# Neighbour lists handled and stored in four groups inside the projection's loop

### What is the reference?

```python
xn = _layernorm(x, axis=-1)
msg_2_1 = features @ W2_1 + b2_1          # features = xn
msg_2_2 = features @ W2_2 + b2_2
...
msg_vect = jax.nn.relu(msg_in[rows] + msg_out[cols])
return jnp.zeros_like(msg_out).at[rows].add(msg_vect)
...
x = x + _L0_gnn_ref(xn, src, dst, ...) + _L0_mix_ref(xn[None], ...)[0]
x = x + _L0_ffn_ref(_layernorm(x, axis=-1)[None], ...)[0]
```

### What was edited?

The 49 blocks are cut into four groups of 13, 12, 12 and 12, each with a semaphore of its own for its gathers. At loop steps 18, 25, 32 and 39 VectorE waits for one group, and masks two blocks a step from there. Eight steps behind each of these, SyncE stores that group's part of `nbl` from within its loop of row stores. ScalarE's store and its wait for it are gone.

```diff
+    GROUP = (0, 13, 25, 37, NH)
+    START = (18, 25, 32, 39)
...
-        s_nbg = sem("e_nbg")
+        s_nbg = [sem(f"e_nbg{g}") for g in range(4)]
...
+        s_nbst = sem("e_nbst")
...
             for s in range(TT):
+                for g in range(4):
+                    if s == START[g] + 8:
+                        sp.wait_ge(s_nb, GROUP[g + 1])
+                        sp.dma_start(tabs.gather[GROUP[g] * 128:GROUP[g + 1] * 128, 2 * D:GW]
+                                     .rearrange("(h l) d -> l h d", l=128),
+                                     nbl[:, GROUP[g]:GROUP[g + 1], :, :].rearrange("p h r e -> p h (r e)").bitcast(F32)
+                                     ).then_inc(s_nbst, 16)
                 sp.wait_ge(s_gc, s + 1)
                 for r in SPLIT:
                     sp.dma_start(rows_g[r, s:s + 1, :], gs[r, s % 4:s % 4 + 1, :]).then_inc(s_stg[s % 4], 16)
+            sp.wait_ge(s_nbst, 16 * 4)
...
+            def group(h):
+                return sum(h >= first for first in GROUP[1:4])
+
             def neighbours(h):
                 pool.indirect_dma_start(nbg[:, h, :, :, :].rearrange("p r k e -> p (r k e)"), None, tabs.halves,
-                                        bass.IndirectOffsetOnAxis(hidx[:, h:h + 1], 0)).then_inc(s_nbg, 16)
+                                        bass.IndirectOffsetOnAxis(hidx[:, h:h + 1], 0)).then_inc(s_nbg[group(h)], 16)
...
-            act.wait_ge(s_nb, NH)
-            act.dma_start(tabs.gather[0:NH * 128, 2 * D:GW].rearrange("(h l) d -> l h d", l=128),
-                          nbl[:, :, :, :].rearrange("p h r e -> p h (r e)").bitcast(F32)).then_inc(s_zst, 16)
-            act.wait_ge(s_zst, 16 * 4)
+            act.wait_ge(s_zst, 16 * 3)
...
-                if s == GATHER0 + NH // 2 + 1:
-                    dve.wait_ge(s_nbg, 16 * NH)
-                for _i in range(4):
-                    if s > GATHER0 + NH // 2 and h < NH:
-                        V.scalar_tensor_tensor(nbl[:, h, :, :], nbg[:, h, :, 1, :], node[:, h:h + 1],
-                                               nbg[:, h, :, 0, :], ALU.is_equal, ALU.mult).then_inc(s_nb, 1)
-                        h += 1
+                for g in range(4):
+                    size = GROUP[g + 1] - GROUP[g]
+                    if s == START[g]:
+                        dve.wait_ge(s_nbg[g], 16 * size)
+                    for h in range(GROUP[g] + 2 * (s - START[g]), min(GROUP[g] + 2 * (s - START[g]) + 2, GROUP[g + 1])):
+                        if s >= START[g]:
+                            V.scalar_tensor_tensor(nbl[:, h, :, :], nbg[:, h, :, 1, :], node[:, h:h + 1],
+                                                   nbg[:, h, :, 0, :], ALU.is_equal, ALU.mult).then_inc(s_nb, 1)
```

### What did one profiled run look like?

One profiled execution on the slowest core, in us unless ns is written; L12 is line 12 of the kernel. 1 busy time (PEld: TensorE's weight loads), 2 busy tenths in 40 slices (PEclk: granted clock), 3 DMA queues, 4 the chain that ended last, 5 costly groups with the idle time before them and its releaser, 6 DMA issues. The chain is left out here.

```text
span 2998.0 us, 50565 instructions
## 1 busy us (share of the span) xinstructions
PE 2535.0 (85%) x12526; PEld 1010.1 (34%) x12526; DVE 2016.0 (67%) x4007; ACT 1336.9 (45%) x2127; POOL 1800.6 (60%) x1921
## 2 busy tenths in 40 slices
PE   4868988888888888888888888888876865999997
PEld 2322222222222222222222222222215653676675
DVE  6778888888887777788788887767654553222222
ACT  1225555555555555455555555555432321333333
POOL 2537777777777777677777777777753322223222
PEclk8989999999999999898889888899878987999999
DMA  8468888888888888788888888888857642124320
GB/s 204 142 202 257 254 251 257 255 253 255 252 249 255 255 257 255 239 264 258 262 264 262 257 263 264 261 259 264 264 183 238 205 144 56 58 70 118 75 58 1
DMA packets 268922, 632.83 MB, mean 211 GB/s; under 512 B 70293, under 2 KB 126102, under 8 KB 268853
## 3 DMA queue, kind: packets, MB, share of 16 engines
q0 software_dynamic: 139360, 500.09, 55.1%
q1 hardware_dynamic: 95481, 107.53, 11.3%
q10 hardware_dynamic: 34012, 24.39, 2.8%
HBM read 559.65 MB, written 78.18 MB: 213 GB/s over the span
## 5 line engine op out<-in xcount | busy, mean ns | idle before, releaser
L746 POOL DMA_INDIRECT gb<-gtab,gidx x1616 | 1533.6, 949 | 556.5 <-issue 457.8
L992 ACT ACTIVATE gb<-gb 128x1024 f32<-128x1024 f32 x808 | 851.0, 1056 | 785.2 <-DVE gb L821 749.0
L821 DVE TENSOR_TENSOR gb<-gb,p_bc 128x1024 f32<-128x1024 f32 x808 | 949.3, 1216 | 269.5 <-DMA gb<-gtab,gidx 130.7
L1077 PE MATMUL p_bc<-win,hotT 32*128 32x512 f32 x3232 | 763.3, 662 | 122.0 <-DVE gb L821 119.3
L1101 PE MATMUL p_win<-gb,edge_hot 128*32 128x512 f32 x3232 | 467.8, 650 | 2.2 <-ACT gb L992 2.2
L1077 PEld LDWEIGHTS p_bc<-win,hotT 32*128 32x128 f32 x3232 | 211.3, 187 | 629.5 <-DVE gb L821 528.3
L1088 PE MATMUL p_win<-ww,own 128*32 128x512 f32 x1616 | 232.1, 698 | 65.9 <-ACT wres L1002 52.0
L830 DVE SCALAR_TENSOR_TENSOR equal<-gb,p_op 128x512 bf16<-128x512 int16 x404 | 274.4, 679 | 0.0
L1808 POOL DMA_INDIRECT out<-y,slot_out x64 | 65.9, 1030 | 344.0 <-DVE y L1895 327.8
L1938 PE MATMUL p_y<-w,hT 128*128 128x256 f32 x1024 | 222.4, 380 | 0.7 <-ACT hT L1826 0.7
L1926 PE MATMUL p_hid<-tokT,w 128*128 128x512 f32 (+1 forms) x512 | 212.7, 576 | 0.9 <-DVE tokT L1864 0.9
(11 more groups left out here) (266 smaller groups left out, 2215.5 us busy)
## 6 DMA issues: line engine op xcount, KB each, us to landing
gb<-gtab,gidx POOLq DMA_INDIRECT x1616
msum<-wres SPq DMA_DIRECT2D x388, 64.0 KB
w<-in_L_ffn_w SPq DMA_DIRECT2D x16, 1024.0 KB, 7.1
rows<-relrows SPq DMA_DIRECT2D x404, 32.0 KB
gtab<-gs SPq DMA_DIRECT2D x50, 224.0 KB
nparts<-msum SPq DMA_DIRECT2D x50, 224.0 KB
ntab<-xr ACTq DMA_DIRECT2D x50, 224.0 KB
hktab<-hkst SPq DMA_DIRECT2D x50, 112.0 KB
```

Of the source, the lines that this page charges most:

```text
L746: pool.indirect_dma_start(gb[:, c, s, :], None, tabs.gather, bass.IndirectOffsetOnAxis(gidx[:, b, s, c:c + 1], 0)).then_inc(s_g[c], 16)
L821: V.tensor_tensor(gb[:, c, u, 0:2 * D], gb[:, c, u, 0:2 * D], p_bc[:, u, :], ALU.add).then_inc(s_add, 1)
L992: S.activation(gb[:, c, u, 0:2 * D], gb[:, c, u, 0:2 * D], ACT.Relu).then_inc(s_relu, 1)
L1077: last = T.matmul(p_bc[:, u, :], hotT[strip, b, c * 128:(c + 1) * 128], win[strip, b, :], start=True, stop=True)
```

### How long did it take before?

| what | before |
| --- | --- |
| median of 3 executions | 2999.74 us (2999.26 to 3008.63) |
| profiled execution, its time | 2999.8 us |
| profiled execution, its span | 2998.0 us |
| busy: PE, DVE, ACT, POOL | 85%, 67%, 45%, 60% of the span |
| mean granted TensorE clock | 0.919 |
| granted clock from 58 to 121 us, 121.8 to 134.5 us, 134.5 to 170 us | 1.00, 0.75, 0.90 |

### Did it help?

Change in run time: -0.67%.

| | before | after |
| --- | --- | --- |
| median | 2999.5 us (2993.58 to 3008.63, 6 runs) | 2980.2 us (2974.55 to 2985.15, 6 runs) |
| ratio to before, 95% interval | | 0.9933 (0.9914 to 0.9951) |
| span of the profiled execution | 2998.0 us | 2977.5 us |
| first gather of the edge stage to its last | 186.6 to 2224.8 us, 2038.2 us | 167.0 to 2205.3 us, 2038.3 us |
| start of the edge stage to the end of the span | 2998.0 - 184.2 = 2813.8 us | 2977.5 - 164.6 = 2812.9 us |

The kernel is 19.3 us (0.67%) faster by the medians. The last two lines say where: nothing behind the projection's stage became shorter by more than 1 us, and that stage ends 184.18 - 164.56 = 19.6 us earlier (how far single traces can carry this is said under "What stays open"). All of the gain was made in it and none was given back in these two executions.

The account below looks back on a forecast made before the run. It took the projection loop as nearly tied between VectorE and TensorE, halted by the gather wait, its stage ending with its stores. Savings of 12.7 + 3 + 3, about 18.5 us, all on the path, gave 2981 us (2974 to 2991 in 8 of 10 cases).

Parts of the forecast that it names:

- The stop: Projection loop, step 33: everything halts 12.68 us until the last gather lands; removing this was to save 12.7 us.
- The groups' readiness: Gather groups ready at about 88, 104, 119, 134.5 us, steps needing them at about 92, 107, 122, 137: no wait.
- The masks: Projection loop: two masks a step over 25 steps cost 6.3 us, against 9.2 us with four over 12; saves 3 us.
- The end of the stage: Projection stage's end: no 1568 KB transfer lands alone; 5 to 6 of 8.6 us after VectorE's end remain, saving 3 us.
- All of it on the path to the end: The whole saving of about 18.5 us reaches the total, since the next stage starts only when the projection's is over.
- The way to the slower side: Edge stage: less TensorE rest lowers its granted clock by a tenth, adding 30 us, for 3011 us; slower overall given 0.03.

### Why was the prediction right?

The prediction was 2981 us, with a range of 2974 to 2991, against a measured 2980.2 us. The main cause of the gain is that VectorE no longer stands still in the middle of the projection's loop until the last of 49 gathers has landed. With that wait alone put back at the same step, VectorE idled 8.71 us (less than the 12.68 us of before, as VectorE came to the wait at 127.6 us, when more gathers were done, and not at 121.8 us), and the stage ended 10.1 us later, counted from the loop's third step. Second comes the list's store: with it in one piece again, behind ScalarE's own loop, the stage ended 5.5 us later. Third the masks' placing: with four a step again, 2.7 us later.

- The stop, forecast at 12.7 us saved. The wait is gone: no mask instruction of the changed kernel waits for a gather, though the last gather starts at 134.4 us, within 0.6 us of where it did with the wait put back. The stop cost more than its own length, which the prediction left out. Behind it TensorE's granted clock is at 0.50, the 1.2 GHz level, and one step takes 3.72 us, both in the kernel before and with the wait put back, where the other masked steps take 2.71 and 2.2 us. Before the change that is 1.0 us on top of the stop, so 13.7 us in all.
- The groups' readiness, forecast with 2.5 to 4 us of room, least for the last group. The last gather starts at 134.4 us; with the wait put back the last one landed 2.4 us behind its start; the first mask of the last group runs at 141.06 us. So the room was about 4.2 us. The loop had started 2.6 us later, and the gathers, which began at 73.0 instead of 70.4 us, with it.
- The masks, forecast at 3 us. In the loop, from the third step to VectorE's end, 114.42 us became 97.86 us. Of these 16.6 us the stop takes 12.7 and the slow clock behind it 1.0, and 2.9 are left for the masks. This is a remainder, but the changed kernel with four masks a step bears it out: it lost 2.7 us. A masked step takes 2.2 us, the upper end of the estimate of 2.14 to 2.2.
- The end of the stage, forecast at 3 us saved with 5 to 6 of the 8.6 us left. This term was mis-sized: 2.92 us are left and 5.7 saved. The prediction let the last row stores land nearly as late as before. But these had been slow because the whole list was being stored beside them. SyncE's last wait for a landed row store was 5.0 us before the change, 1.5 us after it, and 5.2 us again with the store in one piece; and SyncE was through with issuing the last of them 2.8 us behind VectorE's end before, and 0.8 us behind it after.
- What was not foreseen: the loop starts 2.6 us later in the changed kernel's trace. So the sum is 12.7 + 1.0 + 2.9 + 5.7 - 2.6 = 19.7 us, and the next stage starts 19.6 us earlier. That the forecast of 18.5 us came so near is in part luck: two terms that were too small, by the clock's 1.0 and by 2.7 at the stage's end, stood against a late start of 2.6 that it did not have.
- All of it on the path to the end, as forecast, in the two traces compared: from the edge stage's start to the end of the span it is 2813.8 us before and 2812.9 us after. The way to the slower side, a lower granted clock in the edge stage, did not come: it is 0.92 over that stage in both traces. But with the stop put back, and in the kernel before with its masks only moved to a later step, the trace shows the edge stage 10 us longer than in these two, so half the gain's size lies within what a single execution can lose there for reasons not found. Nor did the experiments' medians follow the stage one for one: with the stop put back the stage ended 10.1 us earlier than before the change and the median was 5.8 us lower, with the store in one piece it was 13.7 and 17.1 us. That the total came out within 1 us of the forecast is luck to that extent.

### What carries over to other kernels?

A wait for the last of many transfers on one semaphore, in the middle of a loop, stops everything that hangs on it, and here the slow step behind it came on top (8.7 us of idle and 1.4 us more); groups with semaphores of their own let the consumer follow at the producer's pace, if each group is taken up only where its transfers have landed by the trace. Moving all the masks six steps later, with nothing split, got 12 of the stage's 22 us for a change of one number, though only 6.6 us of the total by the medians; it left the list's store at the stage's end. What follows from the work has to be moved with it. Whether the store has to be cut, or only has to leave earlier, was not tried. At the end of a stage, look at what lands beside the last stores; a large transfer there takes longer itself (12.3 us here, 8.8 us alone) and makes the small ones beside it late.

### What did the hardware show that was not expected?

- The same transfer of 1568 KB in packets of 256 B took 12.2 and 12.3 us beside three tiles' row stores and 8.8 us alone, and the wait for the last row store went from 1.4 or 1.5 us without that transfer beside it to 5.0 and 5.2 us with it.
- An idle of 8.8 us on TensorE, with VectorE's stop put back, was followed by 5.7 us at a granted clock of 0.50, which the loop paid for only once, with about 1.5 us in one step.
- Masks next to running gathers on GpSimd cost no more than without: median 344 ns in both kernels, with a longest of 401 ns in place of 350.
